# The first attention of a two-layer decoder in blocks of four heads, with keys copied on chip

## The edit

A block is now all four heads of a group in one sequence (four blocks per group). Queries and keys are laid out in even and odd halves, each head in a strip of 32 partitions, in unsplit f32; the score product of one head uses 32 rows of TensorE and its own bank, and two products (even, odd) add up. The keys of all eight groups are projected early into `kall`, and a group's 32 rows are copied by DMA into all four strips of `kr`. The sink is a 257th column of the scores, and the exponential accumulates the denominator. GpSimd multiplies the probabilities by its reciprocal before they are transposed. The value product has the values as stationary operand and writes the output already transposed, 64 partitions per head. The output projection runs three blocks behind the scores. The weights of a group are split two groups ahead, loops are unrolled, and GpSimd adds the output bias to x.

```diff
...
+        qT = [[sb(f"qT{i}{e}", [P, T]) for e in range(2)] for i in range(2)]
+        kr = [[sb(f"kr{i}{e}", [P, T]) for e in range(2)] for i in range(2)]
...
+        Pm = [sb(f"P{i}", [P, A0_R, 2, A0_C]) for i in range(2)]
...
+        PT = [k.xn[:, 2 * h:2 * h + 2, :].rearrange("p c q -> p (c q)") for h in range(A0_R)]
...
+        pS = [k.ps(ctx, f"a0_pS{i}") for i in range(A0_R)]
+        pT, pO, pY, pp = (k.ps(ctx, "a0_" + n) for n in ("pT", "pO", "pY", "pp"))
...
+        EARLY = [("k", 0, 0), ("k", 0, 1), ("q", 0, 0), ("q", 0, 1), ("k", 0, 2), ("k", 0, 3), ("q", 0, 2), ("q", 0, 3)]
+        LATER = [("k", 1, c) for c in range(4)]
+        FIRST = len(EARLY)
...
+            def keys_of(g, done, cols=slice(0, T)):
+                rows = slice(32 * (g % 4), 32 * (g % 4) + 32)
+                for e in range(2):
+                    for r in range(A0_R):
+                        sp.dma_start(kr[g % 2][e][32 * r:32 * r + 32, cols], kall[g // 4][e][rows, cols]).then_inc(done, 16)
+            for half in range(2):
+                sp.wait_ge(k_summed, half + 1)
+                keys_of(0, first_kr[half], slice(half * NC, (half + 1) * NC))
+            keys_of(1, kr_in[1])
...
+            def rotate(n, tt, out, done):
+                pool.wait_ge(roped, n + 1)
+                nc.gpsimd.tensor_tensor(out[0], tt[0], tt[3], ALU.subtract)
+                nc.gpsimd.tensor_tensor(out[1], tt[2], tt[1], ALU.add).then_inc(done, 1)
...
+            def normalise(G, par, b, h):
+                pool.wait_ge(rec_ready, G * (2 * NB) + (2 * b + h // 2 + 1))
+                part = Pm[b % 2][:, h, :, 0:S]
+                nc.gpsimd.tensor_tensor(part, part, rec[b % 2][:, h, :].rearrange("p (q o) -> p q o", o=1)
+                                        .to_broadcast([P, 2, S]), ALU.mult).then_inc(normed, 1)
+            def body(G, par, first=False, last=False):
+                for b in range(NB):
+                    if some(G, b, 2):
+                        g, bb = lagged(G, b, 1)
+                        for h in (2, 3):
+                            normalise(g, par, bb, h)
+                    if b == 0 and not first:
+                        rotate_queries(G, par, 1)
+                    if b == 1:
+                        wo_low(G, par)
+                    if b == 2 and not last:
+                        rotate_queries(G + 1, 1 - par, 0)
+                    if b == 3 and G + 2 < A0_G:
+                        w_low(G + 2, par)
+                    for h in (0, 1):
+                        normalise(G, par, b, h)
+                    if first and b == 0:
+                        for h in (2, 3):
+                            normalise(G, par, b, h)
+                        for half in range(2):
+                            rotate_keys(FIRST + 2 * half + 1, 1, half)
...
+            for t in range(NT):
+                nc.gpsimd.tensor_tensor(k.x[:, t, :], k.x[:, t, :], bo[:, :], ALU.add).then_inc(bo_in, 1)
+            for n, (kind, s, c) in enumerate(EARLY):
+                if c % 2 == 1:
+                    if kind == "k":
+                        rotate_keys(n, s, c // 2)
+                    else:
+                        rotate_queries(0, 0, c // 2)
...
+            def exps(G, b, h):
+                I = G * (A0_R * NB) + A0_R * b
+                act.wait_ge(maxed, I + (h + 1))
...
+                for qt in range(2):
+                    out = nc.scalar.activation(Pm[b % 2][:, h, qt, 0:S + 1], nS[:, h, qt, 0:S + 1], ACT.Exp,
+                                               bias=nm[b % 2][:, h, qt:qt + 1], scale=-1.0,
+                                               accum_out=den[b % 2][:, h, qt:qt + 1])
                 out.then_inc(probs, 1)
...
+            def evac_PT(G, b, h):
+                act.wait_ge(turnedP, G * (A0_R * NB) + (A0_R * b + h + 1))
+                if some(G, b, 1):
+                    act.wait_ge(weighed, G * (2 * NB) + (2 * b - 2 + h // 2 + 1))
+                nc.scalar.copy(PT[h], pT[:, :]).then_inc(PT_ready, 1)
+            def high_OT(G, b):
+                act.wait_ge(weighed, G * (2 * NB) + (2 * b + 2))
...
+                high_of(nc, OT[b % 2][0][:, :], pO[:, :]).then_inc(OT_high, 1)
+            def body(G, par, last=False):
+                for b in range(NB):
+                    if some(G, b, 2):
+                        high_OT(*lagged(G, b, 2))
+                    if b == 1:
+                        wo_to_high(G, par)
+                    if b == 3 and G + 2 < A0_G:
+                        w_to_high(G + 2, par)
+                    for h in range(A0_R):
+                        if some(G, b, 1):
+                            evac_PT(*lagged(G, b, 1), h)
+                        exps(G, b, h)
...
+            def invert(G, b, p):
+                dve.wait_ge(probs, G * (A0_R * NB) + (A0_R * b + 2 * p + 2))
+                if some(G, b, 2):
+                    dve.wait_ge(normed, G * (A0_R * NB) + (A0_R * (b - 2) + 2 * p + 2))
+                heads = slice(2 * p, 2 * p + 2)
+                nc.vector.reciprocal(rec[b % 2][:, heads, :], den[b % 2][:, heads, :]).then_inc(rec_ready, 1)
...
             def body(G, par, first=False, last=False):
...
+                for b in range(NB):
+                    if some(G, b, 2):
+                        low_OT(*lagged(G, b, 2))
+                    for h in range(A0_R):
+                        maxima(G, par, b, h)
+                    if first and b == 0:
+                        for t in range(NT):
+                            if t == NT // 2:
+                                invert(G, b, 0)
+                            values(t)
+                    else:
+                        invert(G, b, 0)
+                    if some(G, b, 3):
+                        add_y(*lagged(G, b, 3))
+                    if first and b == 0:
+                        invert(G, b, 1)
+                        for n, (kind, s, c) in enumerate(LATER):
+                            rope_keys(FIRST + n, s, c)
+                    if not last:
+                        rope_queries(G + 1, 1 - par, b)
+                    if not (first and b == 0):
+                        invert(G, b, 1)
+                    if b == 2 and not last:
                         sinks(G + 1, 1 - par)
...
+            def chunk_part(n, weights, c, d, start, stop):
+                off = (d * 2 + c % 2) * P
+                return split_product(nc, bank_of(n)[:, :], [g[:, off:off + P] for g in weights],
+                                     [x[:, d, (c // 2) * NC:(c // 2 + 1) * NC] for x in k.xs], start=start, stop=stop)
...
+            def scores(G, par, b):
...
+                if some(G, b, 1):
+                    pe.wait_ge(maxed, G * (A0_R * NB) + A0_R * b)
+                for qt in range(2):
+                    for e in range(2):
+                        for h in range(A0_R):
+                            strip = slice(32 * h, 32 * h + 32)
+                            c = b * S + qt * P
+                            out = nc.tensor.matmul(pS[h][:, qt * S:(qt + 1) * S], qT[par][e][strip, c:c + P],
+                                                   kr[par][e][strip, b * S:(b + 1) * S], start=(e == 0), stop=(e == 1))
+                out.then_inc(scored, 1)
...
+            def weigh(G, b, p):
+                pe.wait_ge(PT_ready, G * (A0_R * NB) + (A0_R * b + 2 * p + 2))
+                if p == 0 and some(G, b, 1):
+                    pe.wait_ge(OT_ready, G * NB + b)
                 for c in range(2):
...
+                    for h in range(2):
+                        out = nc.tensor.matmul(pO[h * A0_D:(h + 1) * A0_D, p * S:(p + 1) * S], values_at(G, 2 * b + c),
+                                               PT[2 * p + h][:, c * S:(c + 1) * S], start=(c == 0), stop=(c == 1))
+                out.then_inc(weighed, 1)
+            def project_out(G, par, b, qt):
...
+                for p in range(2):
+                    out = split_product(nc, pY[:, qt * D:(qt + 1) * D],
+                                        [g[:, p * S + qt * P:p * S + (qt + 1) * P] for g in OT[b % 2]],
+                                        [g[:, p * D:(p + 1) * D] for g in wos[par]], start=(p == 0), stop=(p == 1))
+                if qt == 1:
+                    out.then_inc(projected, 1)
...
             def body(G, par, first=False, last=False):
...
+                for b in range(NB):
+                    scores(G, par, b)
+                    if first and b == 0:
+                        for t in range(NT):
+                            values_of(t)
+                        for n, (kind, s, c) in enumerate(LATER):
+                            early_chunk(FIRST + n, kind, s, c)
+                        pe.wait_ge(v_ready, NT)
+                    turn = some(G, b, 1)
+                    out = some(G, b, 3)
+                    if turn:
+                        g, bb = lagged(G, b, 1)
+                        turn_P(g, bb, 0)
+                    if out:
```

(228 more changed lines are left out.)

402 lines of the change are left out of this document (140 added, 262 removed).

## What the kernel has to compute

```python
q = jnp.einsum('bqm,muh->bquh', x, Wq) + bq        # x is the layer-normed input
k = jnp.einsum('bkm,mvh->bkvh', x, Wk) + bk
v = jnp.einsum('bkm,mvh->bkvh', x, Wv) + bv
q = _interleaved_rope(q, cos, sin) * SCALE         # pairs (even, odd) of a head's 64 values
k = _interleaved_rope(k, cos, sin) * SCALE
k, v = jnp.repeat(k, 4, axis=2), jnp.repeat(v, 4, axis=2)
scores = jnp.einsum('bquh,bkuh->buqk', q, k)
scores = jnp.where(abs(pos_q - pos_k) <= 128, scores, -1e9)
probs = softmax(concatenate([scores, sink of the head], axis=-1))[..., :-1]
return x_in + jnp.einsum('bquh,uhm->bqm', jnp.einsum('buqk,bkuh->bquh', probs, v), Wo) + bo
```

## The kernel as it stood

| what | us |
|---|---|
| median of three runs | 1311.41 (1311.38 to 1312.08) |
| the profiled execution: its time, and its span | 1313.4, 1311.5 |
| first scores of attention_0 start | 45.98 |
| adding an output tile to x (L567): one, and the one eight later | 332.80, 380.90 |
| TensorE busy, 180 to 210 us, of 30 | 29.92 |
| TensorE busy, 330 to 360 us, of 30 | 30.00 |
| VectorE, ScalarE, GpSimd busy, 330 to 360 us | 25.72, 20.04, 14.75 |
| TensorE, VectorE, ScalarE, GpSimd busy, 0 to 420 us | 393.66, 353.55, 240.55, 214.27 |
| granted clock of TensorE, 0 to 420 us | 1.00 |
| one GpSimd addition of 128x512 (L347) | 1.287 |
| one VectorE rotation step of 128x512 (L503) | 0.749 |

### One profiled run, no edit

One profiled execution on the slowest core, in us unless ns is written; L12 is line 12 of the kernel. 1 busy time (PEld: TensorE's weight loads), 2 busy tenths in 40 slices (PEclk: granted clock), 3 DMA queues, 4 the chain that ended last, 5 costly groups with the idle time before them and its releaser, 6 DMA issues. The chain is left out here.

```text
span 1311.5 us, 22657 instructions
## 1 busy us (share of the span) xinstructions
PE 1130.7 (86%) x7062; PEld 962.6 (73%) x7064; DVE 923.8 (70%) x2556; ACT 669.4 (51%) x1470; POOL 450.4 (34%) x392
## 2 busy tenths in 40 slices
PE   4899999999999898569999379999999979597667
PEld 3688998998999565458888268888888866476556
DVE  6789889889887456435555876676676663669983
ACT  1365665665667366123333256676666644144432
POOL 3746546446442334100000243343333310105730
PEclk9999999999999899579999689999999999788878
DMA  6000000000000500044442000011010000000001
GB/s 223 13 1 22 3 20 20 5 16 20 8 0 1 184 1 1 1 79 116 110 109 58 12 9 20 26 32 29 23 32 19 25 5 1 0 25 24 25 24 45
DMA packets 23642, 45.56 MB, mean 35 GB/s; under 512 B 3398, under 2 KB 10630, under 8 KB 23189
## 3 DMA queue, kind: packets, MB, share of 16 engines
q1 hardware_dynamic: 23572, 44.74, 12.1%
HBM read 43.09 MB, written 1.63 MB: 34 GB/s over the span
## 5 line engine op out<-in xcount | busy, mean ns | idle before, releaser
L421 ACT ACTIVATE sb_xT<-sb_a_nS,sb_a_nm 128x256 f32<-128x256 f32 x256 | 116.6, 504 | 67.4 <-DVE sb_a_nm L535 66.3
L145 PE MATMUL a_pp<-sb_x_high,sb_a_w_low 128*128 128x512 f32 x224 | 100.5, 449 | 34.8 <-POOL sb_a_w_low L1611 20.8
L673 PE MATMUL a_pO<-sb_a_v,sb_a_PT 128*128 (+1 forms) x1024 | 128.5, 268 | 0.0
L673 PEld LDWEIGHTS a_pO<-sb_a_v,sb_a_PT 128*128 128x128 f32 x1024 | 124.4, 192 | 0.0
L535 DVE CUSTOM_DVE_ANT_0 sb_a_nS<-a_pS,sb_a_mask,sb_a_nsink 128x256 f32<-128x256 f32 x256 | 113.1, 478 | 16.1 <-issue 7.7
L1673 ACT ACTIVATE sb_a_t<-a_pp,sb_a_w 64x512 f32<-64x512 f32 x128 | 87.5, 684 | 49.2 <-PE a_pp L145 47.9
L1743 DVE SCALAR_TENSOR_TENSOR sb_a_t<-a_pp,sb_a_w,sb_a_cs 128x512 f32<-128x512 f32 x64 | 47.8, 747 | 74.3 <-ACT sb_a_t L1673 74.3
L429 ACT COPY sb_a_PT<-a_pT 128x512 f32<-128x512 f32 x128 | 73.9, 577 | 34.7 <-PE a_pT L661 34.5
L145 PE MATMUL a_pp<-sb_x_low,sb_a_w_high 128*128 128x512 f32 x224 | 90.8, 405 | 0.0
L145 PE MATMUL a_pp<-sb_x_high,sb_a_w_high 128*128 128x512 f32 x224 | 90.8, 405 | 0.0
L145 PE MATMUL a_pY<-sb_a_wo_high,sb_a_OT_low 128*128 128x256 f32 x256 | 79.8, 312 | 7.3 <-DVE sb_a_OT_low L138 7.2
(11 more groups left out here) (351 smaller groups left out, 3601.8 us busy)
## 6 DMA issues: line engine op xcount, KB each, us to landing
sb_m_cw<-m_table SPq DMA_DIRECT2D x17, 512.0 KB
sb_f_w<-f_w SPq DMA_DIRECT2D x12, 384.0 KB, 3.4
sb_m_gu<-m_gu SPq DMA_DIRECT2D x17, 256.0 KB, 6.6
sb_a_w<-a_w SPq DMA_DIRECT2D x16, 257.0 KB, 2.8
sb_a_w<-a_w SPq DMA_DIRECT2D x8, 387.5 KB, 3.4
sb_m_dn<-m_dn SPq DMA_DIRECT2D x17, 128.0 KB, 6.6
sb_a_wo<-a_wo SPq DMA_DIRECT2D x8, 256.0 KB, 2.6
sb_a_wv<-a_wv SPq DMA_DIRECT2D x8, 256.0 KB, 2.6
```

What stands on the lines that cost most here:

```text
L145: ins = nc.tensor.matmul(out, a[p], b[q], start=start and i == 0, stop=stop and i == 2, **kw)
L421: out = nc.scalar.activation(Pm[u % 4][:, h, :], nS[u % 2][:, h, :], ACT.Exp, bias=nm[(u // 2) % 4][:, 2 * (u % 2) + h:2 * (u % 2) + h + 1 ...
L673: out = nc.tensor.matmul(pO[j % 2][:, c0:c0 + A0_D + 1], PT[u % 2][:, h, c, :], values_at(G, 2 * b + c), start=(c == 0), stop=(c == 1))
```

## Forecast, written ahead of the run

It took a ring of waits through ScalarE to bound attention_0 at 9.7 us a block. Second block at 67 us, 31 blocks and a tail of 10 give 378 against about 424: 46 us less, 1265 us, between 1236 and 1295.

## On the chip

The kernel now needs 4.7% less time.

The kernel now takes 1249.48 us (median of 4 runs, 1247.95 to 1249.98) against 1311.39 us before: the ratio is 0.953, 95% interval 0.951 to 0.955. That is 61.9 us less; the prediction had 46 us less and a range that holds the result. In the profiled executions the spans are 1311.5 and 1247.3 us.

What follows compares the result with a forecast made beforehand.

Steps and rivals of the forecast that it cites:

- the sign: Whole kernel: the change makes it faster, chance 0.91, against 0.02 for no difference and 0.07 for slower.
- TensorE's cost per block: attention_0, TensorE's work for four heads: about 8.4 us a block, where a block took about 12.0 us.
- The value product: attention_0, TensorE: 16 instructions of 256 columns by 64 rows in two column tiles, estimated 1.8 us against 3.6.
- The ring: attention_0, ScalarE: four heads' exponentials and copies, output split, reciprocal and two maxima before the next exponential; 9.7 us a block.
- the further 1.5 us: attention_0, ScalarE: allowance for reading accumulated sums and semaphores, taking the block from 8.2 to 9.7 us.
- The start and the end: attention_0: first scores near 46 us, second block about 67, then 31 blocks and a tail of 10, ending at 378.
- The bias on GpSimd: Start of attention_0: GpSimd adds the bias before its rotations; scores still start near 46 us.
- The price of the other side: attention_0, strips or 64-wide tiles not overlapping: scores 0.22 us each, block 13.4 us, kernel about 1350; slower 0.07.
- the end of attention_0 before the change: Old kernel: attention_0 ended at about 424 us, from which the new end of 378 us was subtracted.
- The later stages: Everything after attention_0: stays as it was, so only the 46 us of attention_0 go.

## Afterwards

### Why the prediction was right, and where its steps missed

The prediction said 1265 us, 46 us less, and 61.9 us went. It had the direction and its reason right, and several of its numbers came out by luck.

**The main cause.** TensorE was full before, at 12.0 us for four heads in one sequence. It now needs 9.0 us: scores 1.9 us instead of 2.8, value product 2.0 instead of 3.3, no transposes of the output (0.5), and 1.7 instead of 2.1 for the chunks, of which there are a third fewer. What this leaves is a ring of waits of 9.8 us a block: a path that leads from one event through TensorE, VectorE and ScalarE back to the same event a block later. From the second block's scores to the last one's, 30 blocks later, are 294.5 us. That the alternation of the score strips carries the sign is shown: with the strips one after the other, and nothing else changed, a block takes 12.67 us and the kernel 1348.7 us (one execution), 39 us slower than before the change. The shares of the value product, the output transposes and the chunks are read from the two traces and were not run singly.

**TensorE's cost per block (8.4 us predicted, 9.0 measured): 0.6 us short, with one wrong reason.** The scores were predicted at 2.0 us and took 1.9. The output projection (1.4 predicted, 1.6 measured) and the chunk (1.4 and 1.7) are short because the first matmul after another kind takes longer to the next one (0.32 us against 0.23 in a chunk), which happens four times a block. The value product was predicted at 1.8 us because its two 64-column tiles would overlap, and took 2.0. With the halves of the two heads one after the other the kernel took 1246.9 us against 1249.5, so their alternation gains nothing. Before, the product took 3.3 us, not the 3.6 of the prediction (eight instructions every 0.84 us). Within a run of eight, an instruction of 65 columns then and one of 256 now both take 0.10 us from start to start. The product became cheaper because it has half as many instructions.

**The ring (9.7 us a block predicted, 9.77 measured, 10.22 in the first block of a group): wrong in path, right in size by luck.** The prediction led it over the exponentials of all four heads and then the split of the output, a reciprocal and the maxima. In the new kernel ScalarE stands idle for 1.28 us and VectorE for 0.65 us on that path in each block, so it needs about 7.8 us. The terms that the prediction named add up to 8.2, and the further 1.5 us that it took for reading sums and for semaphores have no row behind them; they happened to fill the distance to another ring. That one runs over the scores, the first maxima or the first transposes, and only the first two heads' exponentials and the copies around them on ScalarE, and returns over TensorE's last transposes, the value products and half a chunk. With one more 0.5 us copy on ScalarE behind the fourth head the kernel took 1248.9 us, no more than without; between first and second head it took 1264.0. With half a chunk moved out of TensorE's last part the block fell to 9.11 us and the kernel to 1227.4, though nothing was left out: 0.30 of the 0.66 us are a wait that went, the rest is cheaper issue in unbroken runs of one kind of matmul.

**The start and the end: each wrong, and they cancel.** First scores were predicted near 46 us and started at 35.9. The bias on GpSimd was in nobody's way: it ran from 18.4 to 24.0, and the first rotation, at 26.8, still waited 2.8 us for VectorE. The second block was predicted at 67 us and came at 62.1, 4.9 us earlier. The next 30 blocks took 3.5 us more than 30 times 9.7. From the last block's scores to the end the prediction had 19.7 us (a block and a tail of 10), and 21.2 were measured, 1.5 us more. So the end of the stage, predicted at 378 us, was met at 377.8 by luck.

**The price of the other side: a hit by chance too.** For strips that do not overlap the prediction had 0.22 us an instruction, 13.4 us a block and about 1350 us. The strips in turn took 0.15 us, 12.67 us and 1348.7 us. The prediction's own terms do not give 1350: 31 blocks of 13.4 instead of 9.7 us would come to about 1380, and no row stands behind the 0.22 us.

**The step that failed** is the end of attention_0 before the change: the prediction put it at about 424 us, and it is at 436.4. That is 12 of the 16 us by which the gain was too small. First scores at 46, eight groups of 48.1 us and a few us of tail would have given it. Most of the rest lies in the later stages.

**The later stages (predicted to stay)** take 869.5 instead of 875.1 us in the profiles. The first 20.2 us up to the scores of the cross attention became 18.3, with a granted clock of 1.00 instead of 0.89 (1.00 is 2.4 GHz, and a figure below it the mean of a stretch partly at 1.2 GHz). The remaining 3.7 us lie in several stages, with clocks between 0.69 and 1.00. What made them shorter was not tried and stays open.

On the strips the Trainium skill, page "TensorE: Matmul & The Clock Gate", section "Part 3: Packing small matmuls — row/col tiling", says that matmuls in different row groups run at once, with a measured gain of 3.07 for four tiles of 512 columns. The runs here agree: with the strips in turn and in alternation, 0.147 against 0.053 us an instruction is a gain of 2.8 at 256 columns. The Trainium skill, page "TensorEngine Tiling (Array Packing)", section "Tiling Modes", lists two tiles of 128x64 and says that different tiles can execute in parallel. Here the alternation of two such tiles in 32-bit floats gained nothing (1249.5 and 1246.9 us), and the measurement decides.

### What to carry to other kernels

When the fullest engine loses work, look for the ring that is next: follow each wait around one whole period, through all engines, and give every step on it its price. A step of the ring can at times be moved into a gap elsewhere on the same engine; here half a projection chunk, put where TensorE waited anyway and right behind its other half, gave 22 us for nothing. Count matmuls as small as these by instruction, not by column, and order tiles of different row strips in alternation: the order alone was worth 2.9 us in most blocks here, some 87 us in all. A predicted time that comes true is no proof of its steps: give no allowance that has no row behind it. Take the start and the end of the stage from the first and last instruction of its own line before subtracting.

### What the runs showed of the hardware

- Score instructions of 32 rows and 256 columns, from start to start: 0.15 us with eight of the same 32-row strip in a row (32 took 4.91 us), 0.05 us with the strips alternating (2.01 us). A 256-column instruction over all 128 rows took 0.10 us (eight in 1.08 us). Each product of the program shows as two such instructions.
- A 32-bit instruction of the value product took 0.10 us from start to start with 65 moving columns (eight in 1.00 us) and with 256.
- Column tiles: sixteen instructions in four alternating tiles of 32 columns took 1.07 us, 0.05 us each; two tiles of 64 columns took 0.10 us each, alternating or not.
- A change from one kind of matmul to another costs time: a projection chunk took 1.48 us in one piece and 1.68 us in two, and sixteen instructions of the value product 1.88 and 2.02 us.
- GpSimd's multiplication by a broadcast column took 1.04 us for 128x512, where its additions of two full tiles took 1.29.
- Reading the sum that an exponential accumulates shows as 0.19 us in the trace but lengthens the distance to the next exponential only from 0.41 us (two of 0.504 us took 0.91 us before) to 0.50 us.
